# One core of Trainium2, a decoder layer with experts: GpSimd weighs and adds the experts' rows of a sequence

## The chip, the cores and the metric

The kernel runs on one core of a Trainium2 chip. The metric is device time in microseconds (us). Lower is better. The kernel before was timed in three runs.

## The reference

x is 64 sequences of 128 tokens of 128 numbers. The layer is three blocks, each followed by a sum with its input and a layer norm without scale:

```python
x = _layernorm(x + _L0_attn_ref(x, ...))             # causal conv, minGRU scan, gelu feed-forward
x = _layernorm(x + _L0_xattn_ref(x, ctx_1024, ...))  # 16 heads over 120 context rows of each sequence
x = _layernorm(x + _L0_ffn_ref(x, ...))              # 16 experts, the best 2 of each token
# inside _L0_ffn_ref:
return x + _mlp(x, shared_wg, shared_wu, shared_wd) + expert_weighted
```

The change touches the very end. For each token, `expert_weighted` is the sum of two experts' rows, each times its gate value, and the third layer norm is taken over x twice, plus the shared expert, plus this sum.

## The kernel before, in words

The 64 sequences are 16 groups of four (`SEQ = 4`, `G = 16`). A software pipeline (`pipeline`, L355 to 365) runs 17 bodies. In the body numbered t, `a` = group t+1 is in the first block, `b` = t in the attention, `c` = t-1 at the router and the shared expert, `d` = t-3 in the experts, and `es` = [t-5] in the last stage, e. So bodies 0 to 4 have no last stage, bodies 5 to 14 have one group each, and body 15 has two (groups 10 and 11). The last four groups (`e >= TAIL`, TAIL = 12) come after the loop.

Every engine's program is written out by hand in one order, and semaphores tie them together, so an instruction that waits holds up all that stand behind it on its engine. A body has a head (projections of the attention for b, the first layer norm, the router) and then ten slots, s = 0 to 9. A slot s below 8 has the scores of half a sequence:

- TensorE: the transposes of the probabilities of slot s-2 (`b_probs_T`, L684), the scores of slot s (`b_scores`, L661 to 682), in even slots from 4 the output projection of a sequence (`b_wo`, L715), expert matmuls, then probabilities times values of slot s-2 (`b_pv`, L697 to 713). In every second slot `b_pv` waits for `attn_sum` of the sequence before, since that sum reads the same bank. In slot 8 it transposes the third norm of group a (`a_norm_T(a, 2)`, L549), and in the head the output of the first layer norm (`a_x1_T`, L614).
- VectorE: the maxima (`b_max`, L1397), the sum after the output projection and its moments (`b_sum`, L1419; `xa` is its result, which raises `attn_sum`), the copy of the heads (`b_heads_T`, L1407), the reciprocals (`b_recips`, L1403), and, after these, the last stage. Behind the last stage stand steps of group a: `a_norm_low(a, 1)` in slot 3, `a_gru_drive` in slot 5, `a_floored(a, 2)` in slot 7. Next comes `b_max` of the next slot.
- ScalarE: the exponentials and the copies.
- GpSimd (the profile's POOL): the two normalisations of the probabilities (`b_normal`, L1840, `pr` times `ri`), small powers for the norms (`ln`, L1845; `a_normed`, L1799), sums with bias rows, the indirect DMAs that scatter rows to the experts (`c_scatter`, L1859) and those that gather the results (`e_gather`, L1874).

The last stage of one sequence (e, q), where `sums_in` (L376) puts it, is in slots 3, 5, 7 and 9 for bodies 5 to 14, and in each of slots 2 to 9 in body 15. Two gathers on GpSimd have brought the two rows of each token into `gat` [128, 2, 128]; they were issued some slots earlier. Then `e_sum` (L1570) on VectorE does:

```python
V.scalar_tensor_tensor(ys_of(e, q), gat_of(e, q)[:, 0, :], tw[e % KEEP][:, q, 0:1], base[e % KEEP][:, q, :], ...)  # L1580
V.scalar_tensor_tensor(ys_of(e, q), gat_of(e, q)[:, 1, :], tw[e % KEEP][:, q, 1:2], ys_of(e, q), ...)              # L1583
```

and the moments (`bn_stats` L1586, `bn_aggr` L1589). GpSimd makes the reciprocal root (`e_ln`, L1851), VectorE writes the normed rows in the next slot (`e_ln3`, L1591; for q = 3 behind the last slot, ahead of the next body's `a_mixer`), and SyncE stores them. `tw` has the gate values, `base` is twice x plus the shared expert (`c_base`, L1503).

Every second body, where c is odd, scatters the rows of a chunk of two groups. Its scatters 3 to 5, and then 6 and 7, stand in slot 9 on GpSimd (L1943 and L1956), and eight more at the head of the next body (L1912). Below, an even body is one with t even and c odd; an odd body has c even.

Of the kernel before, what the change touches and what calls it, by code (L numbers as in the profile page):

```python
# [17 lines left out]
ALU = mybir.AluOpType  # L18
# [43 lines left out]
def chunk_of(g):  # L62

    return g // 2 if g < 2 * LONE else LONE + g - 2 * LONE
# [20 lines left out]
def chunk_at(n):  # L85
# [29 lines left out]
    "dT": QUADS, "dT_sb": QUADS, "d_up": QUADS, "d_tanh": QUADS, "d_gate": QUADS, "d_act": QUADS, "d_down": QUADS,  # L115
    "d_out": QUADS,

    "gath0": 32, "gath1": 32, "gath2": 32, "gath3": 32, "mix0": 4, "mix1": 4,
    "ln3_stats": 4, "ln3_mv": 4, "ln3_eps": 4, "ln3_rstd": 4, "ln3_out": 4,
}  # L120

SPLIT = ["gru", "ff1", "wk", "wv", "wq", "wrs"]
LATE_LOADS = ["wk", "wv", "wq", "ff2", "wo", "wrs", "wsd"]
ONCE = ["waits_held", "mixer_weights", *[f"{n}_in" for n in LATE_LOADS], "w_hi", "w_lo", "ident", "identb", "mask", "iota", "ones", "gammas", "bq8", "consts", "pads",
        "tri", "onesb", "zeros", "xs_zeroed",
        *[f"xq_last{i}" for i in range(4)], *[f"wq_last{i}" for i in range(4)]]

# [5 lines left out]
def layer_kernel(nc, x, ctxT, w_pw, w_gru, w_ff1, w_ff2, cols, rows, w_q, w_k, w_v, w_o, w_e, w_rs, w_sd, out):  # L133
    with ExitStack() as ctx:  # L134
# [13 lines left out]
        def whole(name, g):  # L148

            return g * PER_GROUP[name] + PER_GROUP[name]  # L150
# [131 lines left out]
        def gat_of(e, q):  # L282
            if e < TAIL:
                return gat[:, q % 2, :, :]
            return gat_last[2 * (e % 2) + q // 2][:, q % 2, :, :]

        def gath_in(e, q):

            before = TAIL * PER_GROUP["gath0"]
            if e < TAIL:  # L290
                return f"gath{q}", whole(f"gath{q}", e)
            if e < TAIL + 3:
                return f"gath{e % 2}", before + (e - TAIL + 2) // 2 * 2 * SEQ * 16
            return f"gath{2 + q // 2}", before + SEQ * 16

        def ys_of(e, q):
            return ys[:, q % 2, :] if e < TAIL else ys_last[e % 2][:, q, :]
# [958 lines left out]
        def _(dve):  # L1256
            V = nc.vector

            dve.wait_ge(sem["mixer_weights"], MIXER_WEIGHTS)
            V.memset(xc[:], 0.0).then_inc(sem["pads"], 1)  # L1260
            dve.wait_ge(sem["pads"], 1)
            V.memset(eps[:], 1e-5).then_inc(sem["consts"], 1)
            V.memset(power[:], -0.5).then_inc(sem["consts"], 1)
            V.tensor_scalar(c_("g_conv", 3), c_("g_conv", 3), 1.0, None, ALU.add).then_inc(sem["gammas"], 1)
# [4 lines left out]
            V.tensor_copy(iota[:], iota_i).then_inc(sem["consts"], 1)  # L1269
            V.tensor_copy(iota_t[:], iota_ti[:]).then_inc(sem["consts"], 1)  # L1270
            V.memset(ones16[:], 1.0).then_inc(sem["consts"], 1)
            dve.wait_ge(sem["consts"], 5)
            V.memset(yq[0][:], 0.0).then_inc(sem["zeros"], 1)
            V.memset(wsd[I:P, :], 0.0)
            V.memset(sT[I:P, :], 0.0).then_inc(sem["zeros"], 1)
# [227 lines left out]
            def c_base(c):  # L1503
                dve.wait_ge(sem["sh_down"], upto("sh_down", c))
                if c >= KEEP:
                    dve.wait_ge(sem["mix0"], whole("mix0", c - KEEP))
                V.scalar_tensor_tensor(base[c % KEEP][:], x2[c % 3][:], 2.0, seqs(m0[:]), ALU.mult, ALU.add).then_inc(sem["base"], 1)

            def c_ranked(k):
# [53 lines left out]
            def d_act(n):  # L1563
# [3 lines left out]
                dve.wait_ge(sem["d_gate"], upto("d_gate", 0, n))  # L1567
                V.tensor_tensor(h_of(n), h_of(n), u[:, 1:4:2, :], ALU.mult).then_inc(sem["d_act"], 1)

            def e_sum(e, q):  # L1570
                dve.wait_ge(sem[gath_in(e, q)[0]], gath_in(e, q)[1])
                if e >= TAIL:
                    stats, mv = st_last[:, e % 2, q, :], mv_last[:, e % 2, q, :]
                else:
                    stats, mv = st3[:, q % 2, :], mv3[:, q % 2, :]
                    if q >= 2:
                        dve.wait_ge(sem["ln3_out"], upto("ln3_out", e, q - 2))
                    elif later(e):
                        dve.wait_ge(sem["ln3_out"], upto("ln3_out", e - 1, q + 2))
                V.scalar_tensor_tensor(ys_of(e, q), gat_of(e, q)[:, 0, :], tw[e % KEEP][:, q, 0:1], base[e % KEEP][:, q, :],  # L1580
                                       ALU.mult, ALU.add).then_inc(sem["mix0"], 1)
                dve.wait_ge(sem["mix0"], upto("mix0", e, q))
                V.scalar_tensor_tensor(ys_of(e, q), gat_of(e, q)[:, 1, :], tw[e % KEEP][:, q, 1:2], ys_of(e, q),  # L1583
                                       ALU.mult, ALU.add).then_inc(sem["mix1"], 1)
                dve.wait_ge(sem["mix1"], upto("mix1", e, q))
                V.bn_stats(stats, ys_of(e, q)).then_inc(sem["ln3_stats"], 1)  # L1586
                dve.wait_ge(sem["ln3_stats"], upto("ln3_stats", e, q))
                settle(dve)
                V.bn_aggr(mv, stats).then_inc(sem["ln3_mv"], 1)  # L1589
# [167 lines left out]
        def _(pool):  # L1757
# [17 lines left out]

            GP.affine_select(out=tri[:], in_=tri[:], pattern=[[1, P]], compare_op=ALU.is_ge, fill=0.0,
                             base=-1, channel_multiplier=-1).then_inc(sem["tri"], 1)
            pool.wait_ge(sem["consts"], 2)
            pool.wait_ge(sem["mixer_weights"], MIXER_WEIGHTS)

            def w_low(names):
# [92 lines left out]
            def e_gather(e, n):  # L1874
# [11 lines left out]
                elif later(e):  # L1886
# [2 lines left out]
                                      in_offset=bass.IndirectOffsetOnAxis(ap=slot[k % 3][:, m, SEQ * (e % 2) + q:SEQ * (e % 2) + q + 1], axis=0)  # L1889
                                      ).then_inc(sem[gath_in(e, q)[0]], 16)  # L1890

            def e_ln4(e):

                pool.wait_ge(sem["ln3_mv"], whole("ln3_mv", e))
                if e >= TAIL + 2:
                    pool.wait_ge(sem["ln3_out"], whole("ln3_out", e - 2))
                GP.tensor_tensor(ve_last[:, e % 2, :], mv_last[:, e % 2, :, 1], eps[:], ALU.add).then_inc(sem["ln3_eps"], SEQ)  # L1897
                pool.wait_ge(sem["ln3_eps"], whole("ln3_eps", e))  # L1898
                GP.tensor_tensor(rs_last[:, e % 2, :], ve_last[:, e % 2, :], power[:], ALU.pow).then_inc(sem["ln3_rstd"], SEQ)
# [5 lines left out]
            def body(a, b, c, d, es):  # L1905
                A, B, C = a is not None, b is not None, c is not None
                if B:
                    a_ln1(b)
                if A:
                    a_normed(a, 0)  # L1910
                busy = C and c and c % 2 == 0
                if busy:  # L1912
                    for n in range(CHUNK, 2 * CHUNK):
                        c_scatter(c // 2 - 1, n)
                if B and not busy:
                    a_x1_bo(b)
                if A and not later(a):
                    a_x_bpw(a)
                if A and not busy:
                    a_x_bff(a)  # L1920
                if es:
                    gathers(es, 0, 1)
                for s in range(PAIRS + LAG):
                    odd = s % 2
                    if A and s == 8 and a + 1 < G:
                        a_x_bpw(a + 1)
                    if B and s < PAIRS:
                        b_normal(b, s, 0)
                    if B and s < PAIRS:
                        b_normal(b, s, 1)  # L1930
                    if es and s == 0:
                        gathers(es, 1, 4)
                    if B and s == 1 and busy:
                        a_x1_bo(b)
                    if A:
                        if s == 2:
                            a_normed(a, 1)
                        elif s == 3 and busy:
                            a_x_bff(a)
                        elif s == 7:  # L1940
                            a_normed(a, 2)
                            a_all(a)
                    if C and c % 2 and s == PAIRS + LAG - 1:  # L1943
                        for n in range(3, 6):
                            c_scatter(c // 2, n)
                    if B and s > LAG + 1 and (not odd or s == PAIRS + LAG - 1):
                        ln(b, (s - LAG) // 2 - (not odd), 2, mv2[:], ve2[:], rs2[:])
                    for e, q in sums_in(es, s):
                        e_ln(e, q)
                    if len(es) == 1 and s in (4, 6):  # L1950
                        gathers(es, s, s + 2)
                    elif len(es) == 2 and 2 <= s < PAIRS:
                        gathers(es, 2 * s, 2 * s + 2)
                    if C and c % 2 and s in (5, 6, 8):
                        c_scatter(c // 2, (5, 6, 8).index(s))
                    elif C and c % 2 and s == PAIRS + LAG - 1:  # L1956
                        for n in range(6, CHUNK):
                            c_scatter(c // 2, n)
                    elif C and closes(c) and c % 2 == 0 and 4 <= s < 8:
                        c_scatter(chunk_of(c), 2 * (s - 4))  # L1960
                        c_scatter(chunk_of(c), 2 * (s - 4) + 1)
                    if A:
                        if s == 2:
                            if not later(a):
                                w_low(SPLIT[2:5])
                        elif s == 4:
                            b_context(a)
                        elif s == 7:
                            if not later(a):
                                w_low(SPLIT[5:])  # L1970
# [53 lines left out]
```

## Time and profile before

| | |
|---|---|
| median of 3 runs | 1461.81 us (1460.66 to 1466.07) |
| the profiled execution: its own time / its span | 1462.32 us / 1460.3 us |
| TensorE (PE) busy, matmuls | 1301.3 us, 89% of the span |
| TensorE weight loads (PEld) | 1068.8 us, 73% |
| VectorE (DVE) | 981.6 us, 67% |
| ScalarE (ACT) | 938.8 us, 64% |
| GpSimd (POOL) | 838.1 us, 57% |
| mean granted TensorE clock | 0.974 of full speed |

The profile is one execution, taken by the hardware profiler. Busy time is the time in which an engine has an instruction under way, an instruction that is held up at a port included. The span runs from the first to the last instruction. 34500 instructions were recorded. A body is best cut at the first instruction of `a_mixer` on VectorE (L1352): body 4 begins at 361.8 us, body 5 at 443.0, body 8 at 691.7, body 9 at 776.4, body 10 at 858.5, and body 15 at 1277.7.

### The profile page before, as it was taken

What the parts mean: (1) busy time and instruction counts of PE and PEld (TensorE: products, weight loads), DVE (VectorE), ACT (ScalarE), POOL (GpSimd) and SP (SyncE); (2) the same over time, 40 slices, a digit from 0 to 9 for tenths busy, and PEclk for the clock granted to TensorE, in tenths of its full rate; (3) what the DMA queues carried; (4) which work ended last, traced back from release to release, by engine and by line L of the source; (5) the groups of instructions that cost most, each with busy time, mean ns of one, the idle gap of its engine ahead of it and who ended that gap; (6) DMA issues with size and microseconds to landing.
All of it is one profiled execution on the core that took longest, in us unless ns stands there. A gap on an engine that the chain in (4) does not pass through costs nothing. (4 is left out here: it accounts for less than half of the span.)

```text
span 1460.3 us, 34500 instructions
## 1 busy us (share of the span) xinstructions
PE 1301.3 (89%) x11280; PEld 1068.8 (73%) x11280; DVE 981.6 (67%) x2625; ACT 938.8 (64%) x3395; POOL 838.1 (57%) x988
## 2 busy tenths in 40 slices
PE   2889898999999999999999999999999999998662
PEld 1667676778787787878777787777777787777552
DVE  3466657665766768777786768767786767677534
ACT  2576757676776767676766767577675767666221
POOL 5343444653466646775567646676467654667454
PEclk9999999999999999999999999999999999999966
DMA  7000000033022312133022322133021321236672
GB/s 229 8 9 9 8 8 9 18 93 95 20 78 76 104 40 72 55 101 107 27 77 74 95 67 70 53 95 103 29 88 43 109 82 46 60 92 180 189 218 80
DMA packets 149425, 109.99 MB, mean 75 GB/s; under 512 B 12736, under 2 KB 144384, under 8 KB 149248
## 3 DMA queue, kind: packets, MB, share of 16 engines
q1 hardware_dynamic: 139328, 89.43, 20.6%
q0 software_dynamic: 8192, 16.79, 4.1%
q8 instruction: 91, 1.49, 0.4%
q10 hardware_dynamic: 1728, 1.57, 0.4%
q14 instruction: 86, 0.70, 0.2%
HBM read 73.14 MB, written 34.60 MB: 74 GB/s over the span
## 5 line engine op out<-in xcount | busy, mean ns | idle before, releaser
L1842 POOL TENSOR_TENSOR pr<-pr,ri 128x480 f32<-128x480 f32 x256 | 251.2, 998 | 304.3 <-DVE ri L1405 301.8
L1079 ACT ACTIVATE pr<-sE,nm 128x120 f32<-128x120 f32 x512 | 177.5, 359 | 208.6 <-DVE nm L1400 207.5
L1079 ACT ACTIVATE pr<-sO,nm 128x120 f32<-128x120 f32 x512 | 178.9, 381 | 0.0
L678 PEld LDWEIGHTS sE<-kT,qT 64*128 64x128 f32 x1024 | 124.0, 188 | 52.4 <-issue 52.4
L711 PE MATMUL pvb<-pT,vv 120*64 120x128 f32 x2048 | 140.3, 279 | 24.2 <-DVE xa L1422 22.7
L1067 ACT ACTIVATE pT<-t 120x512 f32<-120x512 f32 x256 | 143.5, 632 | 21.5 <-PE t L537 21.5
L1871 POOL DMA_INDIRECT sorted_x<-x,slot x128 | 128.6, 1005 | 35.6 <-issue 35.3
L711 PEld LDWEIGHTS pvb<-pT,vv 120*64 120x64 f32 x2048 | 113.0, 138 | 49.2 <-issue 43.6
L678 PE MATMUL sE<-kT,qT 64*128 64x120 f32 x1024 | 147.6, 285 | 0.0
L678 PE MATMUL sO<-kT,qT 64*128 64x120 f32 x1024 | 147.6, 285 | 0.0
L1415 DVE TENSOR_TENSOR hT<-pvb,col 128x512 f32<-128x512 f32 x128 | 87.9, 687 | 82.5 <-PE pvb L711 81.1
L537 PE MATMUL t<-ident_f,pr 128*120 128x128 f32 x1024 | 137.3, 278 | 0.1
L720 PE MATMUL pvb<-wo,hT 128*128 128x128 f32 x1024 | 132.3, 283 | 3.7 <-DVE hT L1415 3.7
L1400 DVE TENSOR_REDUCE nm<-sE 128x4 f32<-128x480 f32 x128 | 83.8, 654 | 75.6 <-PE sO L678 73.7
L720 PEld LDWEIGHTS pvb<-wo,hT 128*128 128x128 f32 x1024 | 120.8, 194 | 14.9 <-DVE hT L1415 11.3
L678 PEld LDWEIGHTS sO<-kT,qT 64*128 64x128 f32 x1024 | 124.0, 188 | 0.0
L537 PEld LDWEIGHTS t<-ident_f,pr 128*120 128x120 f32 x1024 | 118.2, 140 | 7.6 <-issue 3.6
L1079 ACT ACTIVATION_READ_ACCUMULATOR pr<-sO,nm 128x1 f32 x512 | 117.7, 230 | 0.0
L1888 POOL DMA_INDIRECT gat<-sorted_y,slot x96 | 98.8, 1029 | 23.2 <-issue 22.6
L1079 ACT ACTIVATION_READ_ACCUMULATOR pr<-sE,nm 128x1 f32 x512 | 103.9, 203 | 0.0
L1400 DVE TENSOR_REDUCE nm<-sO 128x4 f32<-128x480 f32 x128 | 82.8, 647 | 0.0
L1803 POOL TENSOR_TENSOR rr<-ssf,power 128x4 f32<-128x4 f32 x48 | 49.4, 1028 | 56.0 <-DVE ssf L1285 55.8
(383 smaller groups left out, 3452.3 us busy)
## 6 DMA issues: line engine op xcount, KB each, us to landing
wq<-in_w_e SPq DMA_DIRECT2D x232, 128.0 KB
sorted_y<-yq SPq DMA_DIRECT2D x68, 256.0 KB
xq<-sorted_x SPq DMA_DIRECT2D x58, 256.0 KB
xt<-in_x SPq DMA_DIRECT2D x16, 256.0 KB
sorted_x<-yq SPq DMA_DIRECT2D x16, 256.0 KB, 3.3
cT<-in_ctxT SPq DMA_DIRECT2D x16, 240.0 KB, 3.0
out_y<-y SPq DMA_DIRECT2D x48, 64.0 KB, 1.5
sorted_x<-x,slot POOLq DMA_INDIRECT x128
```

Source lines behind the costliest of these rows:

```text
L537: return nc.tensor.transpose(dst, src, ident[0:src.shape[0], 0:src.shape[0]])
L678: ins = mm(score_banks[r][:, i * S:(i + 1) * S], qT[r * DK:(r + 1) * DK, j, q * T:(q + 1) * T], kT[r * DK:(r + 1) * DK, j, q * S:(q + 1) * ...
L711: ins = mm(pvb[r * DK:(r + 1) * DK, (k // 2) * T:(k // 2 + 1) * T], vv[:, q, h * DK:(h + 1) * DK], pT[:, 4 * r + k // 2, :], start=True, s ...
L720: ins = mm(pvb[:, 0:P], hT[:, j, :], wo[:, j, :], start=(j == 0), stop=(j == NCH - 1))
L1067: f(pT[:, 4 * r:4 * r + 4, :], seqs((t0, t1)[r][0:S, :]), ACT.Copy).then_inc(sem[f"probsT{r}_sb"], 1)
L1079: ins = f(pr[:, p % RING, r, i, :], score_banks[r][:, i * S:(i + 1) * S], ACT.Exp, bias=nm[:, p % 2, r, i:i + 1], accum_out=rsum[:, p % 2, ...
L1400: V.tensor_reduce(nm[:, p % 2, r, :], seqs(score_banks[r][:, 0:4 * S]), AX_X, ALU.max, negate=True).then_inc(sem["negmax"], 1)
L1415: V.tensor_tensor(hT[:, 4 * half:4 * half + 4, :], seqs(pvb[:]), c_(f"bv{4 * half}", 4).unsqueeze(2).to_broadcast([P, 4, T]), ALU.add).the ...
L1803: GP.tensor_tensor(rr[:], ssf[:], power[:], ALU.pow).then_inc(sem["rms"], 1)
L1842: GP.tensor_tensor(pr[:, p % RING, r, :, :], pr[:, p % RING, r, :, :], ri[:, p % 2, r, :, :].to_broadcast([P, 4, S]), ALU.mult).then_inc(s ...
L1871: GP.indirect_dma_start(out=xs[k % 2], out_offset=bass.IndirectOffsetOnAxis(ap=slot[k % 3][:, m, at:at + 1], axis=0), in_=x2[g % 3][:, q % ...
L1888: GP.indirect_dma_start(out=gat_of(e, q)[:, m, :], out_offset=None, in_=yd[k % 3], in_offset=bass.IndirectOffsetOnAxis(ap=slot[k % 3][:, m ...
```

## The change

For groups below TAIL, the two weighing instructions leave VectorE. GpSimd gets `e_mix(e, q)` in the same slots, right behind the two `b_normal` of the slot, with three instructions: the product of both rows with their gate values in place, their sum into `ys`, and the sum with `base`. VectorE's `e_sum` then begins with the wait for `mix1`. Groups from TAIL on keep the two instructions on VectorE. `e_ln` on GpSimd moves from ahead of the slot's gathers and scatters to behind them. The rest is bookkeeping of semaphores: `pads` is folded into `consts`, and two waits follow `mix1` where they followed `mix0`.

```diff
-                    dve.wait_ge(sem["mix0"], whole("mix0", c - KEEP))
+                    dve.wait_ge(sem["mix1"], whole("mix1", c - KEEP))
...
+            def e_mix(e, q):
+                dve.wait_ge(sem[gath_in(e, q)[0]], gath_in(e, q)[1])
...
+
             def e_sum(e, q):
-                dve.wait_ge(sem[gath_in(e, q)[0]], gath_in(e, q)[1])
                 if e >= TAIL:
                     stats, mv = st_last[:, e % 2, q, :], mv_last[:, e % 2, q, :]
+                    e_mix(e, q)
...
-                V.scalar_tensor_tensor(ys_of(e, q), gat_of(e, q)[:, 0, :], tw[e % KEEP][:, q, 0:1], base[e % KEEP][:, q, :],
-                                       ALU.mult, ALU.add).then_inc(sem["mix0"], 1)
-                dve.wait_ge(sem["mix0"], upto("mix0", e, q))
-                V.scalar_tensor_tensor(ys_of(e, q), gat_of(e, q)[:, 1, :], tw[e % KEEP][:, q, 1:2], ys_of(e, q),
-                                       ALU.mult, ALU.add).then_inc(sem["mix1"], 1)
                 dve.wait_ge(sem["mix1"], upto("mix1", e, q))
                 V.bn_stats(stats, ys_of(e, q)).then_inc(sem["ln3_stats"], 1)
...
+            def e_mix(e, q):
+                pool.wait_ge(sem[gath_in(e, q)[0]], gath_in(e, q)[1])
+                pool.wait_ge(sem["top_w"], upto("top_w", e))
+                GP.tensor_tensor(gat_of(e, q), gat_of(e, q), tw[e % KEEP][:, q, :].unsqueeze(2).to_broadcast([P, 2, P]),
+                                 ALU.mult).then_inc(sem["weighed"], 1)
+                pool.wait_ge(sem["weighed"], upto("weighed", e, q))
+                if q >= 2:
+                    pool.wait_ge(sem["ln3_out"], upto("ln3_out", e, q - 2))
+                elif later(e):
+                    pool.wait_ge(sem["ln3_out"], upto("ln3_out", e - 1, q + 2))
+                GP.tensor_tensor(ys_of(e, q), gat_of(e, q)[:, 0, :], gat_of(e, q)[:, 1, :], ALU.add).then_inc(sem["mix0"], 1)
+                pool.wait_ge(sem["mix0"], upto("mix0", e, q))
+                pool.wait_ge(sem["base"], upto("base", e))
+                GP.tensor_tensor(ys_of(e, q), ys_of(e, q), base[e % KEEP][:, q, :], ALU.add).then_inc(sem["mix1"], 1)
...
                     if es and s == 0:
                         gathers(es, 1, 4)
+                    for e, q in sums_in(es, s):
+                        e_mix(e, q)
                     if B and s == 1 and busy:
                         a_x1_bo(b)
...
-                    for e, q in sums_in(es, s):
-                        e_ln(e, q)
                     if len(es) == 1 and s in (4, 6):
                         gathers(es, s, s + 2)
...
                         c_scatter(chunk_of(c), 2 * (s - 4) + 1)
+                    for e, q in sums_in(es, s):
+                        e_ln(e, q)
                     if A:
```

## Rows read from the trace of the kernel before

**Rows 1.** Bodies 4, 9, 10: us, busy PE, PEld, DVE, ACT, POOL, PEclk, DMA share, GB/s

```profile
361.84:442.96 81.12, 78.89 (x709) 65.15 (x708) 55.17 (x149) 57.80 (x211) 39.37 (x45) 1.00 0.15 45
...
776.41:858.52 82.11, 78.03 (x692) 64.65 (x691) 58.77 (x157) 57.74 (x211) 53.95 (x64) 1.00 0.33 96
858.52:943.56 85.04, 81.34 (x709) 66.45 (x708) 63.68 (x170) 57.77 (x211) 50.53 (x61) 0.98 0.18 52
```

**Rows 2.** Tile ys, VectorE's second weighing: ns min/median/max, first and last start

```profile
L1583 DVE SCALAR_TENSOR_TENSOR ys<-gat,tw,ys x48: 350/957/2492, 480.4 to 1364.8; 128x128 f32<-128x128 f32 x48
```

**Rows 3.** Groups on GpSimd by shape: busy us, mean ns, idle before

```profile
L1810 POOL TENSOR_TENSOR xn<-xm,rr 128x512 f32<-128x512 f32 x16 | 16.6, 1039 | 1.3
...
L1784 POOL TENSOR_TENSOR ff_s_lo<-qT,ff_s_hi 128x512 fp32r<-128x512 f32 x1 | 1.3, 1263 | 0.0
...
L1784 POOL TENSOR_TENSOR gru_s_lo<-qT,gru_s_hi 128x256 fp32r<-128x256 f32 x1 | 0.7, 723 | 6.4 <-ACT gru_s_hi L961 6.4
```

**Rows 4.** Timeline of slots 3 and 4, odd body (start us, us, engine, line)

```profile
812.17 1.98 POOL L1842 TENSOR_TENSOR pr<-pr,ri 128x480 f32<-128x480 f32 x2 [0.86 <-DVE ri L1405]
...
814.33 0.29 DVE L1586 BATCH_NORM_STATS2 st<-ys 128x6 f32<-128x128 f32 x1
...
816.68 0.29 DVE L1422 TENSOR_TENSOR xa<-pvb,x1b 128x128 f32<-128x128 f32 x1
...
817.49 1.05 PE L711 MATMUL pvb<-pT,vv 120*64 120x128 f32 x16
...
819.44 0.99 POOL L1842 TENSOR_TENSOR pr<-pr,ri 128x480 f32<-128x480 f32 x1 [3.22 <-DVE ri L1405]
```

**Rows 5.** Timeline of slot 4 in an even body

```profile
732.62 0.28 DVE L1422 TENSOR_TENSOR xa<-pvb,x1b 128x128 f32<-128x128 f32 x1
...
733.04 1.09 PE L711 MATMUL pvb<-pT,vv 120*64 120x128 f32 x16
```

**Rows 6.** Timeline of slots 5 and 6, odd body

```profile
826.90 2.02 POOL L1842 TENSOR_TENSOR pr<-pr,ri 128x480 f32<-128x480 f32 x2
...
828.11 0.29 DVE L1586 BATCH_NORM_STATS2 st<-ys 128x6 f32<-128x128 f32 x1
...
832.26 1.09 PE L711 MATMUL pvb<-pT,vv 120*64 120x128 f32 x16 [1.70 <-DVE xa L1422]
```

**Rows 7.** Timeline of slots 7 and 8, even body

```profile
757.95 1.97 POOL L1842 TENSOR_TENSOR pr<-pr,ri 128x480 f32<-128x480 f32 x2 [1.18 <-DVE ri L1405]
...
760.11 0.29 DVE L1586 BATCH_NORM_STATS2 st<-ys 128x6 f32<-128x128 f32 x1
...
760.90 1.04 POOL L1803 TENSOR_TENSOR rr<-ssf,power 128x4 f32<-128x4 f32 x1 [0.98 <-DVE ssf L1285]
...
762.03 1.03 POOL L1810 TENSOR_TENSOR xn<-xg,rr 128x512 f32<-128x512 f32 x1
...
763.38 0.66 PE L537 MATMUL ma<-ident_f,xn 128*128 128x128 f32 x4
```

**Rows 8.** Timeline from slot 9 of an even body into the next head

```profile
773.40 0.29 DVE L1422 TENSOR_TENSOR xa<-pvb,x1b 128x128 f32<-128x128 f32 x1 [0.84 <-PE pvb L720]
...
776.24 1.03 POOL L1871 DMA_INDIRECT sorted_x<-x,slot  x1 [0.18 <-issue]
...
777.57 0.96 POOL L1871 DMA_INDIRECT sorted_x<-x,slot  x1 [0.30 <-issue]
...
780.68 1.10 DVE L1368 TENSOR_SCALAR x<-xz,mv,rs 128x128 f32<-128x128 f32 x4
...
781.21 0.95 PE L537 MATMUL ma<-ident_f,x 128*128 128x128 f32 x4
```

**Rows 9.** Same columns: first scores of slot 6 to those of 7, bodies 8 and 9

```profile
742.07:752.77 10.70, 8.37 (x78) 7.20 (x78) 8.75 (x19) 5.76 (x23) 7.24 (x10) 0.85 0.21 65
826.40:835.83 9.43, 7.12 (x80) 6.02 (x79) 8.88 (x19) 5.50 (x23) 4.60 (x7) 1.00 0.22 64
```

**Rows 10.** TensorE's waits in body 15 (us in total, times, longest)

```profile
PE m L829 <- DMA wq<-in_w_e: 7.4, 4, 3.1
```

More of the change, by code:

```diff
@@ L116 @@
     "d_out": QUADS,
-    "gath0": 32, "gath1": 32, "gath2": 32, "gath3": 32, "mix0": 4, "mix1": 4,
+    "gath0": 32, "gath1": 32, "gath2": 32, "gath3": 32, "weighed": 4, "mix0": 4, "mix1": 4,
     "ln3_stats": 4, "ln3_mv": 4, "ln3_eps": 4, "ln3_rstd": 4, "ln3_out": 4,
@@ L123 @@
 LATE_LOADS = ["wk", "wv", "wq", "ff2", "wo", "wrs", "wsd"]
-ONCE = ["waits_held", "mixer_weights", *[f"{n}_in" for n in LATE_LOADS], "w_hi", "w_lo", "ident", "identb", "mask", "iota", "ones", "gammas", "bq8", "consts", "pads",
+ONCE = ["waits_held", "mixer_weights", *[f"{n}_in" for n in LATE_LOADS], "w_hi", "w_lo", "ident", "identb", "mask", "iota", "ones", "gammas", "bq8", "consts",
         "tri", "onesb", "zeros", "xs_zeroed",
@@ L1259, in _ @@
             dve.wait_ge(sem["mixer_weights"], MIXER_WEIGHTS)
-            V.memset(xc[:], 0.0).then_inc(sem["pads"], 1)
-            dve.wait_ge(sem["pads"], 1)
+            V.memset(xc[:], 0.0).then_inc(sem["consts"], 1)
+            dve.wait_ge(sem["consts"], 1)
             V.memset(eps[:], 1e-5).then_inc(sem["consts"], 1)
@@ L1271, in _ @@
             V.memset(ones16[:], 1.0).then_inc(sem["consts"], 1)
-            dve.wait_ge(sem["consts"], 5)
+            dve.wait_ge(sem["consts"], 6)
             V.memset(yq[0][:], 0.0).then_inc(sem["zeros"], 1)
@@ L1568, in d_act @@
                 V.tensor_tensor(h_of(n), h_of(n), u[:, 1:4:2, :], ALU.mult).then_inc(sem["d_act"], 1)
+            def e_mix(e, q):
+                dve.wait_ge(sem[gath_in(e, q)[0]], gath_in(e, q)[1])
+                V.scalar_tensor_tensor(ys_of(e, q), gat_of(e, q)[:, 0, :], tw[e % KEEP][:, q, 0:1], base[e % KEEP][:, q, :],
+                                       ALU.mult, ALU.add).then_inc(sem["mix0"], 1)
+                dve.wait_ge(sem["mix0"], upto("mix0", e, q))
+                V.scalar_tensor_tensor(ys_of(e, q), gat_of(e, q)[:, 1, :], tw[e % KEEP][:, q, 1:2], ys_of(e, q),
+                                       ALU.mult, ALU.add).then_inc(sem["mix1"], 1)
             def e_sum(e, q):
-                dve.wait_ge(sem[gath_in(e, q)[0]], gath_in(e, q)[1])
                 if e >= TAIL:
                     stats, mv = st_last[:, e % 2, q, :], mv_last[:, e % 2, q, :]
+                    e_mix(e, q)
                 else:
@@ L1777, in _ @@
                              base=-1, channel_multiplier=-1).then_inc(sem["tri"], 1)
-            pool.wait_ge(sem["consts"], 2)
+            pool.wait_ge(sem["consts"], 3)
             pool.wait_ge(sem["mixer_weights"], MIXER_WEIGHTS)
```

## The prediction, made before any run of the changed kernel

> **What bounds the kernel now.** I read the stretches body by body first, then the timeline of single slots, then the waits. TensorE sets the pace. In bodies 9 and 10 it is busy 78.03 of 82.11 us and 81.34 of 85.04 us [rows 1]. VectorE is busy 58.8 and 63.7 us there and GpSimd 54.0 and 50.5 us, so neither is full. The other engines matter only where they come late for TensorE. Since TensorE has only some 4 us of idle time in a body, nearly every microsecond by which one of them is later than now is a microsecond more.
>
> The last stage costs little today. Body 4 has none and takes 81.12 us; body 9 has one and takes 82.11, body 10 takes 85.04 [rows 1]. That caps what the change can give back. The question is therefore when VectorE gets past the last stage in its slot, because the steps for which TensorE waits stand behind it.
>
> **What is removed.** VectorE loses two instructions per sequence, 48 times each. In the middle they take 0.35 us when alone, but the median of the second is 0.96 us [rows 2]: it starts beside the second `b_normal` and is held until GpSimd is done. In slot 3 of body 9 the two normalisations run 812.17 to 814.15 us and VectorE's moments start at 814.33 [rows 4]; in slot 5, 826.90 to 828.92 and 828.11 [rows 6]; in slot 7 of body 8, 757.95 to 759.92 and 760.11 [rows 7]. So VectorE is past its weighing at about the time at which GpSimd ends its normalisations, or up to 0.8 us before.
>
> The Trainium skill (SBUF — State Buffer, "Who interferes with whom") says that a VectorE instruction with two SBUF inputs is locked out by a GpSimd instruction that reads SBUF, and the reverse. The 0.96 against 0.35 us agrees. By that rule alone the change would free VectorE of the lock; it is rival two.
>
> **What is added.** Three GpSimd instructions per sequence, behind the two normalisations, in a chain, and VectorE waits for the last. None of them is in the trace. Differences of two tensors took 1.263 us at 128x512 and 0.723 us at 128x256 [rows 3]: 2.1 ns per element and 0.18 us fixed. A sum of 128x128 is then 0.18 + 128 x 2.1 ns = 0.45 us. The product with a broadcast factor took 1.04 us at 128x512 [rows 3]; with the same fixed part it is 1.68 ns per element, so 0.61 us at 128x256. Each dependent instruction starts 0.1 us after the one before (power ends 761.94, product starts 762.03 [rows 7]). Sum: 0.61 + 0.45 + 0.45 + 2 x 0.1 = 1.7, with the hand to VectorE **1.75 us**. If time were all in the elements it would be 0.52 + 0.32 + 0.32 = 1.2 us, and if a 128x128 sum cost as much as the 128x256 row, 0.72 x 3 + 0.2 = 2.4 us. I take 1.75, since the two shapes of the difference fix both parts.
>
> The Trainium skill (GPSIMD Engine Reference, "Performance versus the Vector engine") gives about 2.6 cycles per element at 1.2 GHz for two inputs, 2.2 ns. By it the sums would be 0.46 us each, and the product 0.18 + 0.55 = 0.73 us. That would add 0.1 us per sequence, some 3 us in all.
>
> **When VectorE comes past it.** The moments now start 1.75 us after the normalisations:
> - slot 3: 814.15 + 1.75 = 815.90 against 814.33, **1.55 us later**;
> - slot 5: 828.92 + 1.75 = 830.67 against 828.11, **2.55 later**. The normalisations are late there, since GpSimd splits the context first;
> - slot 7: 759.92 + 1.75 = 761.67 against 760.11, **1.55 later**;
> - slot 9: no normalisations stand ahead, GpSimd comes early, and VectorE waits 0.84 us for TensorE's output projection behind it anyway [rows 8]. Nothing won or lost.
>
> **What of it reaches TensorE**, with what is queued behind:
> - Slot 3 to 4. `b_max` and `b_sum` follow; `b_pv` waits for the sum. In body 9 the sum ends at 816.97, and the matmuls start at 817.49 [rows 4]. A waiting matmul starts 0.15 us after such a sum, so 0.37 us of cover: 1.2 us of stall. In body 8 the sum ends 732.90 and the matmuls start 733.04 [rows 5]: no cover, 1.55.
> - Slot 5 to 6. TensorE already waits 1.70 us for the sum [rows 6]. The whole 2.55 is added. The scan for group a stands behind it too and moves along.
> - Slot 7 to 8. `a_floored(a, 2)` is behind the moments; then GpSimd's power and product, which end at 763.06, and TensorE's transposes of them at 763.38 [rows 7]. 0.2 to 0.3 us of cover; but the norm's output of the sequence is late too, and `a_norm_low` and the feed-forward matmuls stand behind that. I take 1.5.
> - End of even bodies. `e_ln` of q = 3 now stands behind scatters 6 and 7 (776.24 to 778.53 [rows 8]), 2.5 us with the gaps. VectorE waits for it ahead of `a_mixer`. The first norm's output ends 780.68 + 0.34, and TensorE transposes it at 781.21 [rows 8], so no cover: 2.5.
> - GpSimd's own queue: ahead of the normalisations of slot 4 it idles 3.22 us [rows 4], before those of slot 7 1.18 [rows 7]. That hides the 1.75 us of work for the next slot's normalisations and for gathers and scatters. If it were not hidden, rival three holds.
> - The renamed waits on `base` and `tw` and the folded start semaphore cost nothing: they look five groups back, or run once.
>
> Per pair of bodies: odd 1.2 + 2.55 + 1.5 = 5.25, even 1.55 + 2.55 + 1.5 + 2.5 = 8.1, together 13.35 us. Bodies 5 to 14 are five pairs: **67 us**.
>
> **The clock.** In body 8 the matmuls after the wait of slot 6 ran at a lower granted clock (mean 0.85 over 10.70 us), in body 9 not (1.00 over 9.43) [rows 9]. The loss is 1.25 us. It happens in four of the ten bodies now. With waits of over 4 us in that place I expect it in all ten: 6 x 1.25 = **7.5 us**. Bounds: 0 and, should a second wait per body do it too, 20.
>
> **Body 15** has eight sequences, one per slot. At the worst each costs 1.55, 12 us; at the best nothing, where TensorE waits for expert weights (7.4 us in four waits [rows 10]). I take **5**. The four groups after the loop are as before.
>
> Sum: 67 + 7.5 + 5 = 79.5 us on the profiled execution's 1462.32, which lies 0.5 above the median of the runs. Forecast: 1541 us.
>
> **The rivals.**
> 1. *Half is absorbed.* Cover that I don't see takes the stalls of slots 4 and 8, and the clock stays: 10 x 2.55 + 5 x 2.5 = 38, 1500 us. For it: VectorE idles in nearly every slot. Against: these two steps have 0 to 0.4 us of cover. 0.14.
> 2. *VectorE is freed, and the kernel gets faster.* The place is the odd slots. VectorE is held at the port there; without the two instructions its steps would come earlier if GpSimd's three ended before VectorE's two do today. That is within 0.2 us of the end of the normalisations in slot 3, against 1.2 at the shortest bound, and that is the point from which it decides. The price is at most what the last stage costs today: 5 x 1.0 + 5 x 3.9 = 25 us [rows 1]; at 0.7 of it, 1445. This is the outcome of the SBUF page's lock rule. 0.04.
> 3. *GpSimd becomes the bound.* If normalisations of the next slot come late as well, say 1 us in each of 40 slots: 1541 + 40 = 1581 us. Against it are the idle 3.22 and 1.18 us. 0.05.
> 4. *Nothing changes*, since all of it fits in waits: 0.03.
>
> **How the numbers follow.** The forecast has 0.74. Its own range is 1508 (the short chain, no clock loss, body 15 free) to 1568 (a chain of 2 us, more clock loss, body 15 at 12). The range given takes in rival one: 1497 to 1568. A measurement can tell about 0.5%, 7 us, from no change. Faster 0.04, within 0.5% 0.03, slower 0.93.
>
> **What would show it.** In the changed profile VectorE's moments should be released by GpSimd's last sum, 1.6 to 1.9 us behind the second normalisation. TensorE's wait for `xa` ahead of `b_pv` should grow from 1.7 to over 4 us in slot 6 and appear at over 1 us in slot 4. A wait for the first norm's output should appear in the heads behind even bodies only. Even bodies should take some 93 us, odd ones some 88. It is wrong if the moments start earlier than now, if those waits don't grow, or if bodies keep to 82 to 85 us.

## The result, and the profile after

The changed kernel takes 1544.4 us, the median of 8 runs (1541.44 to 1549.38). The kernel before took 1461.65 beside it, also the median of 8 (1459.86 to 1466.07). The ratio is 1.0566 [1.0551, 1.0582]. The forecast was 1541 us. The profiled execution of the changed kernel took 1542.86 us for itself, with a mean granted clock of 0.962 (0.974 before).

The first part of the page of the changed kernel:

```profile
span 1541.1 us, 34690 instructions
...
PE 1326.8 (86%) x11280; PEld 1086.3 (70%) x11280; DVE 911.5 (59%) x2529; ACT 940.3 (61%) x3395; POOL 905.9 (59%) x1132
```

VectorE has lost 70 us of work (981.6 before) and GpSimd has gained 68 (838.1), and both are busy for 59% of the span. Neither is full. TensorE executes the same 11280 matmuls but is busy for 25.5 us longer (1301.3 before). Where the extra busy time lies is shown below, by the clock of single stretches.

The stretches of the changed kernel, in the columns of [rows 1]: body 4, which has no last stage; body 9; body 10; all of bodies 5 to 14; and body 15 with what follows. Below them, bodies 5 to 14 and the rest of the kernel before.

```profile
362.80:443.90 81.10, 78.86 (x708) 65.11 (x708) 55.13 (x149) 57.90 (x211) 39.40 (x45) 1.00 0.15 45
...
806.30:895.40 89.10, 79.72 (x673) 65.06 (x672) 53.23 (x148) 56.80 (x208) 57.23 (x74) 0.96 0.30 87
895.40:989.90 94.50, 86.27 (x728) 70.92 (x726) 57.56 (x162) 58.92 (x215) 58.68 (x74) 0.95 0.16 48
...
443.90:1352.00 908.10, 820.70 (x7006) 673.96 (x7004) 552.56 (x1540) 578.85 (x2111) 579.11 (x741) 0.97 0.23 67
...
1352.00:1541.10 189.10, 122.16 (x1085) 102.31 (x1083) 94.37 (x310) 70.05 (x225) 114.41 (x147) 0.84 0.50 146
```

```profile
1277.69:1460.30 182.61, 123.26 (x1104) 104.65 (x1102) 103.57 (x326) 70.24 (x226) 103.86 (x125) 0.84 0.53 152
443.00:1277.70 834.70, 795.14 (x6987) 655.01 (x6986) 613.35 (x1621) 577.60 (x2110) 522.02 (x620) 0.99 0.25 73
```

Body 4 takes 81.10 us, as before (81.12). Body 9 goes from 82.11 to 89.10, and body 10 from 85.04 to 94.50. The ten bodies together take 73.4 us more and what follows 6.5 more. Subtract the busy time of TensorE from each stretch of ten bodies: it idles 87.4 us where it idled 39.6, so **47.8 us are added idle time and 25.6 us are added busy time**. The remaining 0.9 us of the difference of the spans lies ahead of body 5. Note that a body is cut at an instruction of VectorE. In the changed kernel the cuts behind even bodies come later against TensorE's program: the stretch of ten bodies has 19 matmuls more (7006 against 6987) and what follows has 19 fewer, some 2 us of work that moved from one stretch to the other. So even bodies look a little too long, and the odd ones behind them a little too short.

GpSimd's groups by shape in the changed kernel (busy us, mean ns, idle before):

```profile
L1898 POOL TENSOR_TENSOR gat<-gat,tw 128x256 f32<-128x256 f32 x48 | 29.4, 613 | 0.1
L1905 POOL TENSOR_TENSOR ys<-gat 128x128 f32<-128x128 f32 x48 | 22.2, 461 | 3.8
L1908 POOL TENSOR_TENSOR ys<-ys,base 128x128 f32<-128x128 f32 x48 | 22.0, 458 | 3.8
```

The three durations are close to those that the sum used: 0.61, 0.45 and 0.45 us. The waits of the changed kernel (engine, line and what it waited for: us in total, times, longest):

```profile
DVE st L1589 <- POOL ys L1908: 122.2, 37, 4.6
...
PE pvb L711 <- DVE xa L1422: 63.7, 36, 4.0
...
PE ma L537 <- POOL xn L1813: 29.1, 16, 13.5
...
PE ma L537 <- DVE x L1368: 9.1, 5, 1.8
```

The wait of `b_pv` for `xa` grew from 22.7 us in 19 times to 63.7 in 36. The wait for the third norm of group a (`xn`) grew from 22.0 in 7 times to 29.1 in 16. The one in the head, for `x`, was not there before, and comes five times, once behind each even body; the fifth lies in body 15.

The waits of TensorE in the ten bodies alone (443.90 to 1352.00 us), and below them those of the kernel before (443.00 to 1277.70 us):

```profile
PE pvb L711 <- DVE xa L1422: 52.2, 25, 4.0
PE ma L537 <- POOL xn L1813: 8.1, 10, 0.8
PE ma L537 <- DVE x L1368: 7.3, 4, 1.8
PE ma L541 <- DVE nT_lo L1294: 2.5, 9, 0.3
PE ma L537 <- DVE hs L1338: 1.6, 4, 0.6
```

```profile
PE pvb L711 <- DVE xa L1422: 17.2, 10, 1.9
PE ma L537 <- DVE hs L1338: 6.1, 10, 0.6
PE ma L537 <- POOL xn L1810: 0.6, 1, 0.6
PE ma L541 <- DVE nT_lo L1294: 0.5, 2, 0.3
```

Four waits grew by 51.8 us together, and one shrank by 4.5: that for `hs`, the scan of group a. The difference, 47.3, is nearly all of the 47.8.

The timeline of slots 3 and 4 in body 9 shows how the first grows; it answers to [rows 4].

```profile
843.62 1.93 POOL L1845 TENSOR_TENSOR pr<-pr,ri 128x480 f32<-128x480 f32 x2 [0.86 <-DVE ri L1405]
845.52 0.61 POOL L1898 TENSOR_TENSOR gat<-gat,tw 128x256 f32<-128x256 f32 x1
846.21 0.46 POOL L1905 TENSOR_TENSOR ys<-gat 128x128 f32<-128x128 f32 x1
846.75 0.46 POOL L1908 TENSOR_TENSOR ys<-ys,base 128x128 f32<-128x128 f32 x1
847.31 0.29 DVE L1589 BATCH_NORM_STATS2 st<-ys 128x6 f32<-128x128 f32 x1 [2.85 <-POOL ys L1908]
849.64 0.28 DVE L1422 TENSOR_TENSOR xa<-pvb,x1b 128x128 f32<-128x128 f32 x1
850.07 1.09 PE L711 MATMUL pvb<-pT,vv 120*64 120x128 f32 x16 [0.96 <-DVE xa L1422]
...
852.06 0.99 POOL L1845 TENSOR_TENSOR pr<-pr,ri 128x480 f32<-128x480 f32 x1 [2.84 <-DVE ri L1405]
```

VectorE has nothing to do for 2.85 us: it stands idle until GpSimd's third instruction is done. The moments start 1.76 us behind the end of the normalisations (845.55), and `xa`, `b_max` and the matmuls shift with them. Slots 5 and 6 answer to [rows 6]:

```profile
859.16 1.93 POOL L1845 TENSOR_TENSOR pr<-pr,ri 128x480 f32<-128x480 f32 x2
...
862.84 0.29 DVE L1589 BATCH_NORM_STATS2 st<-ys 128x6 f32<-128x128 f32 x1 [4.22 <-POOL ys L1908]
...
866.39 0.28 DVE L1422 TENSOR_TENSOR xa<-pvb,x1b 128x128 f32<-128x128 f32 x1
...
866.82 1.59 PE L711 MATMUL pvb<-pT,vv 120*64 120x128 f32 x13 [3.63 <-DVE xa L1422]
```

TensorE's wait grew from 1.70 to 3.63 us, and its matmuls then run at 1.2 GHz for a while, in a body whose slot 6 was at 1.00 before [rows 9]. In even bodies the wait in this place is longer still; this is body 8:

```profile
774.32 1.55 PE L711 MATMUL pvb<-pT,vv 120*64 120x128 f32 x16 [4.03 <-DVE xa L1422]
```

The stretch of low clock in body 9 is a row of its own in the columns of [rows 1]:

```profile
866.97:870.38 3.41, 3.41 (x24) 3.08 (x23) 2.97 (x9) 2.16 (x13) 0.79 (x1) 0.50 0.00 0
```

Last, the head behind even body 8, which answers to [rows 8]:

```profile
804.20 0.96 POOL L1874 DMA_INDIRECT sorted_x<-x,slot  x1 [0.30 <-issue]
...
805.46 0.57 POOL L1852 TENSOR_TENSOR rs<-ve,power 128x1 f32<-128x1 f32 x1
806.07 0.35 DVE L1608 TENSOR_SCALAR y<-ys,mv,rs 128x128 f32<-128x128 f32 x1 [3.08 <-POOL rs L1852]
...
810.53 1.11 DVE L1368 TENSOR_SCALAR x<-xz,mv,rs 128x128 f32<-128x128 f32 x4
810.92 0.84 PE L537 MATMUL ma<-ident_f,x 128*128 128x128 f32 x3 [1.82 <-DVE x L1368]
```

The reciprocal root of the last sequence is made behind the scatters; VectorE stands still 3.08 us for it, and TensorE 1.82.

### The profile page after: what moved, and what is told of

Same layout as the page of the kernel before. It is cut to its first block and busy times, and to the rows that moved or that the text cites. A ratio compares the mean times of both kernels' runs of the same rounds, so it can differ in the third digit from the quotient of the medians.

```text
span 1541.1 us, 34690 instructions
## 1 busy us (share of the span) xinstructions
PE 1326.8 (86%) x11280; PEld 1086.3 (70%) x11280; DVE 911.5 (59%) x2529; ACT 940.3 (61%) x3395; POOL 905.9 (59%) x1132
## 5 line engine op out<-in xcount | busy, mean ns | idle before, releaser
L711 PE MATMUL pvb<-pT,vv 120*64 120x128 f32 x2048 | 146.4, 287 | 65.2 <-DVE xa L1422 63.7
L711 PEld LDWEIGHTS pvb<-pT,vv 120*64 120x64 f32 x2048 | 116.8, 141 | 91.8 <-issue 86.2
L537 PE MATMUL t<-ident_f,pr 128*120 128x128 f32 x1024 | 142.5, 285 | 0.1
L537 PEld LDWEIGHTS t<-ident_f,pr 128*120 128x120 f32 x1024 | 124.1, 145 | 7.8 <-issue 3.8
L1589 DVE BATCH_NORM_STATS2 st<-ys 128x6 f32<-128x128 f32 x48 | 14.0, 292 | 122.2 <-POOL ys L1908 122.2
```

Of the source, the lines that this page charges most:

```text
L537: return nc.tensor.transpose(dst, src, ident[0:src.shape[0], 0:src.shape[0]])
L711: ins = mm(pvb[r * DK:(r + 1) * DK, (k // 2) * T:(k // 2 + 1) * T], vv[:, q, h * DK:(h + 1) * DK], pT[:, 4 * r + k // 2, :], start=True, s ...
```

## The experiments

Two theories were to be told apart. The **wait theory**, that of the prediction: VectorE's later steps stand behind a wait for GpSimd's chain, and TensorE waits for those. The **load theory**: GpSimd has more to do, or the two engines hold each other at the port, and the place of the wait matters little.

**Only the order of `e_ln` undone.** In the changed kernel:

```diff
+                    for e, q in sums_in(es, s):
+                        e_ln(e, q)
                     if len(es) == 1 and s in (4, 6):
                         gathers(es, s, s + 2)
...
-                    for e, q in sums_in(es, s):
-                        e_ln(e, q)
                     if A:
```

> The changed kernel with one part undone: the small power for the last norm stands again ahead of the slot's gathers and scatters on GpSimd. Order theory (the head's stall behind even bodies comes from this move alone): TensorE's wait for the first norm's output, 1.8 us in five heads, is gone and with it the low-clock stretch that follows it, about 1.5 us each, so 1544 - 16 = 1528 us, ratio to the kernel before 1.045. Load theory (the added GpSimd work is the price, wherever it stands): no change, 1544 us.

Measured: 1525.59 us beside 1465.32, ratio 1.0410 [1.0383, 1.0438]. The head's wait for `x` is gone from the list of waits, while `b_pv`'s for `xa` stands at 63.8 us. By the ratios, 1.0566 and 1.0410, the move of `e_ln` is worth some 23 us; between the two profiled executions it is 17 (1542.86 and 1525.80). Its stalls were forecast at 5 x 2.5 = 12.5, and TensorE's measured wait is 9.1 in all. Bodies 9 and 10 of this run, and all of bodies 5 to 14, show more (columns as above):

```profile
800.30:888.20 87.90, 79.90 (x692) 65.99 (x691) 52.98 (x148) 57.72 (x211) 58.97 (x76) 0.98 0.31 90
888.20:978.00 89.80, 81.31 (x709) 66.66 (x708) 57.67 (x162) 57.72 (x211) 56.80 (x73) 0.98 0.17 50
444.50:1334.80 890.30, 808.24 (x6986) 665.40 (x6986) 551.89 (x1540) 577.62 (x2110) 577.91 (x740) 0.98 0.24 68
```

The ten bodies take 890.3 us where they took 908.1. The clock is 0.98 here and 0.95 to 0.96 in bodies 9 and 10 of the changed kernel. The stretches of low clock in the heads are gone with the wait. In the changed kernel such a stretch begins 1.4 us behind the end of the wait (810.92):

```profile
812.36:815.77 3.41, 3.41 (x14) 2.97 (x14) 1.94 (x7) 1.14 (x4) 2.86 (x4) 0.50 0.05 13
```

**Only the order of `e_ln` changed**, in the kernel before. The same lines moved the other way.

> The kernel before with only this move made: the weighing stays on VectorE. Order theory: the first norm's output comes 2.5 us late behind five even bodies and nothing else changes, 5 x (1.8 to 2.5) and up to 1.5 us of clock each: 1471 to 1480 us. If the stall needs GpSimd's added work too: 1462 us.

Measured: 1481.68 beside 1465.32, 1.0119 [1.0097, 1.0141]. The wait for `x` in the head is there with 9.4 us in 5 times, longest 2.2. So the move is a cost by itself: 16 to 17 us without the weighing, and 17 to 23 with it.

**The sequence of slot 5 back on VectorE**, for groups below 10. VectorE does both weighings for q = 1, GpSimd skips them:

```diff
             def e_sum(e, q):
...
+                    if e < TAIL - 2 and q == 1:
+                        e_mix(e, q)
                 dve.wait_ge(sem["mix1"], upto("mix1", e, q))
```

> The changed kernel with the weighing of the second sequence of each group (slot 5, bodies 5 to 14) back on VectorE. Wait theory (each slot costs what VectorE comes later there): slot 6's wait falls back from 4 to 1.7 us, ten times 2.55, and the low clock behind it to every second body, some 8 us: 1544 - 33 = 1511 us. Load theory: a quarter of the sequences carry a quarter of the loss, 1544 - 20 = 1524 us.

Measured: 1514.91 beside 1465.32, 1.0336 [1.0314, 1.0357]. The wait theory gave 1511 us, which is 1.034, and the load theory 1524 us, 1.043. Without the hand-over of this one sequence of four, 1.0566 - 1.0336, or 34 us of the 83, are gone. It is the one whose normalisations come late. `b_pv`'s wait falls from 63.7 to 43.1 us, and of the ten stretches of low clock at slot 6's wait in bodies 5 to 14 one is left.

**The sequence of slot 9 back on VectorE.** The same edit with q == 3.

> The changed kernel with the weighing of the fourth sequence of each group (slot 9, bodies 5 to 14) back on VectorE. Wait theory: nothing is won or lost in slot 9, since no normalisations stand ahead of GpSimd's three instructions there and VectorE waits for TensorE anyway: ratio 1.054 to 1.059 to the kernel before, that of the changed kernel. Load theory (each sequence on GpSimd costs the same): a fifth less loss, ratio 1.044.

Measured: 1543.78 beside 1463.35, 1.0563 [1.0543, 1.0582]. That is the changed kernel's time. The same amount of work moved back gives 34 us in slot 5 and nothing in slot 9. The load theory cannot say this.

**The load without the wait.** The kernel before, with VectorE weighing as it did; GpSimd does the three instructions too, in the odd bodies 5 to 13, into a spare tile that nobody waits for in the slot.

```diff
+                GP.tensor_tensor(seqs(spare_f, 2), gat_of(e, q), tw[e % KEEP][:, q, :].unsqueeze(2).to_broadcast([P, 2, P]), ALU.mult)
...
+                GP.tensor_tensor(spare_f[:, 0:P], spare_f[:, 0:P], spare_f[:, P:2 * P], ALU.add)
...
+                GP.tensor_tensor(spare_f[:, 0:P], spare_f[:, 0:P], base[e % KEEP][:, q, :], ALU.add)
```

> The order and the work of the kernel before, and in the five odd bodies from 5 to 13 GpSimd does the three added instructions as well, in the changed kernel's places, into a spare tile that nobody waits for in those bodies. Load theory: these bodies take 88 to 89 us as in the changed kernel, 5 x 7 = 35 us in all, 1500 us. Wait theory: GpSimd's idle time hides the work, at most 0.5 us a body by port conflicts and late small powers, within 4 us of the kernel before.

Measured: 1465.10 beside 1463.35, 1.0015 [1.0005, 1.0024]. An odd body of it:

```profile
948.60:1031.60 83.00, 78.45 (x692) 64.80 (x692) 59.17 (x156) 57.83 (x211) 60.44 (x76) 1.00 0.32 95
```

GpSimd is busy 60.4 us, more than in the changed kernel's body 9 (57.2), and the body takes 83.0 us, not 89.1. GpSimd has the room. Some 0.9 us a body is left as the price of the load, since the same body (11) took 82.1 us before. Were the load theory right, five such bodies would cost over 30 us. It falls, and rival three of the prediction with it. Even bodies are not loaded in this run; they are in the versions below that mix earlier.

**A shorter chain.** The changed kernel without the third sum; twice x plus the shared expert is left out of the output of groups 0 to 11.

```diff
-                GP.tensor_tensor(ys_of(e, q), ys_of(e, q), base[e % KEEP][:, q, :], ALU.add).then_inc(sem["mix1"], 1)
+                pool.sem_inc(sem["mix1"], 1)
```

> The changed kernel without the third GpSimd instruction: the sum with base (twice x plus the shared expert) is left out for groups 0 to 11, so each chain is 0.54 us shorter. Wait theory: VectorE comes 0.54 us earlier in slots 3, 5 and 7 and each passes it on to TensorE (in slot 3 of odd bodies and slot 7 too, since their cover is used up): 10 x 3 x 0.54 = 16 us and some 3 in body 15, 1525 us, ratio 1.043. Load theory: the busy time taken from GpSimd is 22 us; if a quarter of its time were the price as in run e6, no more than 2 us.

Measured: 1522.54 beside 1466.24, 1.0395 [1.0372, 1.0419]. Taking 0.54 us (one sum starts 846.21, the next 846.75 in the timeline above) from each chain is worth some 25 us by the ratios, and 23 between the profiled executions. The ten bodies are a row:

```profile
443.40:1332.30 888.90, 815.51 (x7004) 668.95 (x7004) 552.54 (x1540) 578.22 (x2111) 561.79 (x701) 0.97 0.24 69
```

They take 19.2 us less than in the changed kernel, and what follows 3.0 less. TensorE idles 14.0 us less in them, 1.4 a body, where three chains times 0.54 make 1.6. The other 5.2 us are busy time. `b_pv`'s wait falls to 51.4.

**GpSimd's context split later.** In slot 5 `b_context` stands ahead of the normalisations. Here it goes behind the weighing:

```diff
-                        elif s == 4:
+                        elif s == 5:
                             b_context(a)
```

> The changed kernel, but GpSimd splits the context in slot 5 behind the weighing, not in slot 4 ahead of slot 5's normalisations. If slot 5 costs 2.55 us rather than 1.55 because the normalisations are late behind the split, VectorE's moments in slot 5 come some 1.0 us earlier: ten times 1.0, ratio 1.049 to 1.051, a little less with the clock. If the lateness has another source (the reciprocals), no change, 1.056.

Measured: 1537.15 beside 1463.35, 1.0514 [1.0496, 1.0531]; `b_pv`'s wait is 56.2 us, longest 3.3 where it was 4.0. So the split ahead of the normalisations is part of why slot 5 is the dear one: some 8 us of the 34.

**The mix one sequence earlier.** If the wait is the cause, work that is done before VectorE asks for it should cost nothing. With `e_ln` back in its old place, GpSimd mixes in slot s what VectorE takes in slot s+2; body 15 stays as changed.

```diff
-                    for e, q in sums_in(es, s):
+                    for e, q in (sums_in(es, s) if len(es) == 2 else sums_in(es, s + 2) if s < PAIRS else []):
                         e_mix(e, q)
```

> GpSimd does the same three instructions for each sequence, but one sequence earlier (slots 1, 3, 5, 7 for the moments of slots 3, 5, 7, 9; body 15 as in the changed kernel), and the power stands where it stood before. Wait theory: VectorE never waits for GpSimd and has 1.5 to 2.3 us less to do in slots 3, 5, 7; the wait of slot 6, 1.7 us in ten bodies, and some low clock go as well, so it is faster than the kernel before: 1440 us, 1432 to 1452. Load theory: GpSimd has the same work, so it stays near 1528 to 1544 us, at any rate above 1462.

Measured: 1461.73 beside 1465.32, 0.9976 [0.9964, 0.9987]. All of the loss is gone. The run with only `e_ln` put back, above, differs from this one in the place of the mix alone, and had 1.0410: so the place of the mix is worth 0.043, some 63 us, with the same instructions on the same engine. But the expected gain over the kernel before, some 22 us (1440 us), mostly stayed out, a miss. Two things took part of it. Body 15 and what follows took 190.0 us where the kernel before took 182.6:

```profile
1269.30:1459.30 190.00, 124.95 (x1104) 105.65 (x1102) 91.34 (x310) 70.66 (x226) 115.62 (x149) 0.84 0.52 146
```

And in slot 7 the mix stood ahead of group a's norm on GpSimd; TensorE's wait for `xn` was 27.6 us in 15 times.

**The same, behind group a's norm, with body 15 on VectorE:**

```diff
+                    if len(es) == 1 and s < PAIRS:
+                        for e, q in sums_in(es, s + 2):
+                            e_mix(e, q)
                     for e, q in sums_in(es, s):
                         e_ln(e, q)
```

> Run e4 with two things changed: the three instructions stand behind the norm of group a in the slot, ahead of the last stage's power, and the eight sequences of body 15 stay on VectorE. In e4 bodies 5 to 14 were 9 us shorter in all than before, and the rest 7 longer. Expected: the rest as before, and TensorE's wait for the third norm, 0.5 to 0.9 us in each body, smaller, so 10 to 18 us faster than the kernel before, ratio 0.988 to 0.993. If what cost the time in body 15 is something else, ratio 0.997 as e4.

Measured: 1455.65 beside 1463.35, 0.9955 [0.9939, 0.9972]; less than expected again. Body 15 now cost what it did before, and the waits for `xn` are down to 21.3 us in 6 times. But one more step was behind the mix: `e_ln`. Its timeline in slot 8:

```profile
845.73 1.25 POOL L1821 TENSOR_TENSOR xm<-xt,row 128x512 f32<-128x512 f32 x1
845.79 1.28 DVE L1610 TENSOR_SCALAR y<-ys,mv,rs 128x128 f32<-128x128 f32 x1 [1.46 <-POOL rs L1854]
...
847.78 0.50 PE L541 MATMUL ma<-nT_hi,ff_s_hi 128*128 128x512 f32 x1 [1.30 <-DVE nT_lo L1294]
```

VectorE waits 1.46 us for the reciprocal root; behind its normed rows stands `a_norm_low`, and TensorE waits 1.30 us for that.

**`e_ln` first, then the mix.** The two loops of the last diff in the other order.

> Run e7 with one pair of lines swapped: in a slot GpSimd does the last stage's small power first and the three instructions for the next sequence behind it. In e7 the normed rows of the third sequence came late (the power stood behind the weighing), a_norm_low stands behind them on VectorE, and TensorE waited 1.3 to 1.4 us for it in slot 9 of the bodies 5 to 13. Wait theory: that wait falls back to the 0 to 0.3 us of the kernel before, ten times 1.2, ratio 0.986 to 0.990. If the wait comes from elsewhere, the ratio stays at 0.9955.

Measured: **1442.56 us beside 1466.24, 0.9845 [0.9832, 0.9859]**. This is 24 us below the kernel before, and by the ratios some 105 below the changed one; it is a little more than was expected. Bodies 9 and 10 of it, then slots 3 and 4 of body 9:

```profile
769.10:850.30 81.20, 78.04 (x691) 64.64 (x690) 53.21 (x148) 57.75 (x211) 59.77 (x76) 1.00 0.33 97
850.30:932.00 81.70, 79.15 (x710) 65.25 (x709) 59.06 (x163) 57.81 (x211) 57.41 (x73) 1.00 0.19 54
```

```profile
804.89 1.93 POOL L1847 TENSOR_TENSOR pr<-pr,ri 128x480 f32<-128x480 f32 x2 [0.86 <-DVE ri L1405]
805.63 0.28 DVE L1591 BATCH_NORM_STATS2 st<-ys 128x6 f32<-128x128 f32 x1
...
808.81 0.61 POOL L1900 TENSOR_TENSOR gat<-gat,tw 128x256 f32<-128x256 f32 x1
...
810.21 1.04 PE L711 MATMUL pvb<-pT,vv 120*64 120x128 f32 x16
```

The moments start beside the normalisations, not behind the mix, and `b_pv` in slot 4 starts without a wait. A body takes 81.2 and 81.7 us, nearly as one without a last stage does (81.1), and the clock is 1.00. In these bodies GpSimd does the same instructions as in the changed kernel; only their place differs. The 24 us are not all waits: bodies 5 to 14 take 814.6 us, 20.1 less than before, of which TensorE's idle time is 10.7 and its busy time 9.4, and the four stretches of low clock of the kernel before are gone.

## Why the prediction was right, and where it was not

**The sum.** Forecast 79.5 us, measured 80.5 between the two profiled executions (1542.86 - 1462.32). That it is so near is in part luck: the stalls were put 19 us too high and the clock some 12 or more too low, and the two errors nearly cancel.

**The chain** held: 0.61 + 0.46 + 0.46 us with gaps of 0.08, and 1.76 us from the normalisations to the moments where 1.75 was worked out. For the sums, the estimate from the Trainium skill's 2.6 cycles (GPSIMD Engine Reference, "Performance versus the Vector engine") had been 0.46 us, which the measured 0.461 and 0.458 bear out. For the product with its broadcast factor that estimate had been 0.73, and the measured 0.613 decides.

**The stalls** were put too high. Forecast 67 us in bodies 5 to 14, measured 47.8 of added idle time. Place by place, for the ten bodies together:

| | forecast, us | measured, us |
|---|---|---|
| slot 4 | 13.8 | 12.8: 0.9 to 1.0 in odd bodies, 1.5 in even ones (1.9 in body 10) |
| slot 6, the wait for `xa` | 25.5 | 20.7: from 1.5 to 1.9 before to 3.5 to 3.7 in odd and 3.7 to 4.0 in even bodies |
| slot 6, the wait for the scan | 0 | 4.5 less than before |
| slot 8 | 15 | 11.0: `xn` 7.5, `nT_lo` 2.0, `b_pv` 1.5 |
| heads behind even bodies | 12.5 | 7.3: 1.82 in each of four; the fifth lies in body 15 |

The step that failed most is that of slot 6, "The whole 2.55 is added", with the scan that "moves along": 16.2 us in place of 25.5. Two things are missing in it. First, TensorE waited 0.6 us for the scan behind `b_pv` in each of the ten bodies before, and the longer wait for `xa` takes most of that in: 1.6 us of 6.1 are left. Second, the delays were taken one by one against the old timeline. From the start of the normalisations of slot 5 to the moments it was 1.21 us [rows 6] and is 3.68 (859.16 to 862.84), 2.47 more, about as forecast. But the normalisations themselves begin earlier against those of slot 4: 7.46 us behind them before (819.44 to 826.90 [rows 4, 6]), 7.10 now (852.06 to 859.16). That takes 0.36 us off, so 2.1 us are left in body 9, and 1.93 was measured. That TensorE's stall in slot 4 is what lets GpSimd catch up is the likely reading, not one that a run has tested. In slot 8 (0.4 us in odd bodies) and in the head (0.7 us) there was cover that I had not seen; which steps give it I have not traced.

**The clock** was put too low. Forecast 7.5 us, measured 25.6 us of added busy time. In bodies 5 to 14 of the changed kernel there are 15 stretches at half clock, where there were 4: one at the wait of slot 6 in each of the ten bodies, as forecast, and also one in each of four heads (the row at 812.36) and one at slot 4's wait in body 10. Two of them, in bodies 5 and 10, last 6.8 us instead of 3.4. TensorE is busy 53.4 us in the 15 and 13.7 in the 4. At full clock that would take half, so some 20 us of the 25.6 are the clock, by this estimate. Some 2 us are the 19 matmuls that the cut moved, and the remaining 3 or 4 are not assigned. So two parts of the term were too small: a stretch costs 1.7 us by its length, not 1.25, and the second waits of a body had been left to the bound of 20, which was nearer than the value taken.

**The order of `e_ln`** was taken at 12.5 us and is 17 (profiled executions) to 23 (ratios), the low clock in the heads included. **Body 15** was taken at 5 and is 6.5. The waits for `base` and `tw` and the folded start semaphore cost nothing that a trace shows.

**Its tests** came out, apart from two that missed narrowly in part of the bodies. The moments are released by the last sum 1.76 us behind the normalisations, and the head's wait is behind even bodies alone. The wait in slot 4 was to be over 1 us and is 0.9 to 1.0 in odd bodies and 1.5 in even ones. Slot 6 was to go over 4 us and went to 3.5 to 3.7 in odd bodies and 4.0 in four of the five even ones. Odd bodies take 89, one above the forecast, even ones 91.4 to 94.5 (forecast 93). The lower end of the prediction's own range, 1508, comes out at some 1513 from its own terms; nothing hangs on it.

**The rivals.** One (half absorbed) fell: the stalls of slots 4 and 8 came, 24 us of the 29 forecast, and the clock did not stay. Three fell with the unawaited load. Two needed the sums to be done before VectorE asks; in the order of the change they aren't. Its price was right, though: it had put the last stage at 25 us at most in the kernel before, and the last version, which mixes one sequence earlier, is 24 us faster than that kernel. The lock rule (Trainium skill, SBUF — State Buffer, "Who interferes with whom") names a cause for VectorE's 0.96 instead of 0.35 us [rows 2], and in bodies 5 to 14 of that version these instructions are gone from VectorE; how much of the 24 us is the lock and how much the instructions themselves was not separated.

## What to carry to other kernels

Moving work to a less busy engine pays only if its result is there before the giving engine asks for it; in programs with a fixed order, give it its place one step earlier before moving it at all (here 1.0410 against 0.9976, with nothing but the place of three instructions changed, and 0.9845 when it also stood behind the steps for which others wait). Price a hand-over by every step that stands behind the wait, and take the delays together, since a stall in one place can take in a wait behind it (here 4.5 us of 6.1). A wait of TensorE costs its length and, where the clock falls behind it, more: here some 20 us of clock came on 47.8 us of waits.

## What the runs showed of the hardware that was not expected

- 0.54 us taken from a chain that runs three times a body was worth 1.9 us a body: 1.4 of waits and 0.5 of busy time.
- GpSimd's three instructions, unawaited, beside a VectorE that works on, cost 1.75 us in all for five bodies, though GpSimd is busy over 60 of 83 us in one.
- A VectorE instruction with one tensor input and two scalars is held as well: `y` at 845.79 took 1.28 us, beside a GpSimd sum from 845.73 to 846.98, and takes 0.35 us alone (806.07). Not beside every GpSimd instruction: in the same trace it took 0.34 us at 832.29, though it starts while a normalisation is under way (831.56 to 832.54).
- TensorE fell to 1.2 GHz also behind short waits: 1.82 us in the head (810.92, the low stretch from 812.36).
